# Scratch rows written in eight parts from ScalarE's queue, the convolution's lo pass ordered behind the next pairs, and a reordered beginning

**Trace summary.** One profiled execution on the slowest core, in us unless ns is written; L12 is line 12 of the kernel. 1 busy time (PEld: TensorE's weight loads), 2 busy tenths in 40 slices (PEclk: granted clock), 3 DMA queues, 4 the chain that ended last, 5 costly groups with the idle time before them and its releaser, 6 DMA issues.

```text
span 1738.4 us, 22782 instructions
## 1 busy us (share of the span) xinstructions
PE 1508.1 (87%) x8624; PEld 747.6 (43%) x8624; DVE 1255.2 (72%) x1785; ACT 577.5 (33%) x896; POOL 329.6 (19%) x209
## 2 busy tenths in 40 slices
PE   3237888867888876788999999999999999999998
PEld 2225666543333334343444444444444444444443
DVE  4338999857999999866758568478477487586544
ACT  2336777742222221333223223232233233232221
POOL 2225666654544541000000000000000000000000
PEclk9768999997999997899999999999999999999999
DMA  6773443304111110201101002002011011000001
GB/s 226 175 179 111 120 141 104 105 22 109 32 35 31 31 31 1 73 0 37 37 1 48 26 1 71 4 11 62 0 35 39 2 37 37 1 1 1 25 25 49
DMA packets 59976, 90.16 MB, mean 52 GB/s; under 512 B 4660, under 2 KB 37940, under 8 KB 59352
## 3 DMA queue, kind: packets, MB, share of 16 engines
q1 hardware_dynamic: 56816, 80.25, 16.3%
q10 hardware_dynamic: 3048, 8.41, 1.5%
HBM read 61.31 MB, written 27.26 MB: 51 GB/s over the span
## 4 chain that ended last, share of the span: by engine, by line
PE 53%; DVE 5%; ACT 1%; issue 0%; DVEq 0%; ACTq 0%
PE ff_p_gate L1267 18%; PE ff_p_down L1283 17%; PE ff_p_up L1267 17%; DVE ff_w_lo L1166 1%; DVE ff_hidden L1394 0%; DVE ff_gated L1391 0%; DVE weights L854 0%; DVE ctx_transposed L1370 0%; DVE ff_tanh_arg L1386 0%; DVE ff_hidden_lo L1399 0%; ACT ff_hidden_hi L1340 0%; ACT ff_tanh L1337 0%; DVE sign_bits L843 0%; DVE ff_stats L882 0%; DVE ff_cubic L1385 0%
## 5 line engine op out<-in xcount | busy, mean ns | idle before, releaser
L1267 PE MATMUL ff_p_gate<-ctx_transposed,norm_t 128*128 128x512 f16 x1024 | 308.8, 383 | 9.0 <-DVE ff_w_lo L1166 5.4
L1267 PE MATMUL ff_p_up<-ctx_transposed,norm_t 128*128 128x512 f16 x1024 | 305.1, 380 | 0.2 <-DVE ff_hidden L1394 0.2
L979 PE MATMUL p_conv<-pairs_hi,toeplitz_halves 128*128 128x512 f16 x640 | 197.0, 382 | 54.3 <-issue 42.0
L1283 PE MATMUL ff_p_down<-norm_t,ff_hidden_hi 128*128 128x512 f16 x512 | 194.7, 380 | 3.2 <-DVE residual L1364 3.0
L1267 PE MATMUL ff_p_gate<-ctx_transposed,ff_w_lo 128*128 128x512 f16 x512 | 196.4, 384 | 0.0
L1283 PE MATMUL ff_p_down<-ff_w_lo,ff_hidden_hi 128*128 128x512 f16 x512 | 194.8, 380 | 0.0
L1283 PE MATMUL ff_p_down<-norm_t,ff_hidden_lo 128*128 128x512 f16 x512 | 194.7, 380 | 0.0
L1267 PE MATMUL ff_p_up<-ctx_transposed,ff_w_lo 128*128 128x512 f16 x512 | 194.0, 379 | 0.0
L1332 ACT ACTIVATE ff_cubic<-ff_p_gate 128x512 f32<-128x512 f32 x128 | 76.3, 596 | 349.0 <-PE ff_p_gate L1267 349.0
L1385 DVE TENSOR_SCALAR ff_cubic<-ff_cubic 128x512 f32<-128x512 f32 x128 | 54.5, 426 | 184.8 <-ACT ff_cubic L1332 184.3
L343 POOL TENSOR_TENSOR p_lo<-p,p_hi 128x512 f16<-128x512 f32 x128 | 152.9, 1199 | 164.2 <-ACT p_hi L572 163.8
(11 more groups left out here) (145 smaller groups left out, 2480.7 us busy)
## 6 DMA issues: line engine op xcount, KB each, us to landing
qk_rows<-qk SPq DMA_DIRECT2D x96, 128.0 KB, 2.0
qk_stacked<-qk_rows SPq DMA_DIRECT2D x64, 192.0 KB, 2.7
codes<-packed SPq DMA_DIRECT2D x16, 768.0 KB
code_scales<-scales SPq DMA_DIRECT2D x16, 768.0 KB
toeplitz_rows<-norm_t SPq DMA_DIRECT2D x1, 10240.0 KB, 54.2
toeplitz_halves<-toeplitz_rows SPq DMA_DIRECT2D x32, 256.0 KB, 3.1
ctx_natural<-ctx_natural_in ACTq DMA_DIRECT2D x8, 512.0 KB, 3.7
ctx_transposed<-ctx_t ACTq DMA_DIRECT2D x4, 1024.0 KB, 6.4
```

Of the source, the lines that this page charges most:

```text
L979: last = nc.tensor.matmul(pY[r][:, c * PAIRS:(c + 1) * PAIRS], toe[:, g % TR, half, cols], v_[:, g % KR, pairs_of], start=(n == 0), stop=( ...
L1267: last = nc.tensor.matmul(bank[:], w[:, r, hc // 2, third, e, cols], x_[:, q, e, tokens], start=(m == 0), stop=(m == 11))
L1283: last = nc.tensor.matmul(pD[t][:], h_[:, k % 2, tile], w[:, r, hc // 2, 2, hc % 2, :], start=(hc == 0 and m == 0), stop=(hc == HC - 1 and ...
```

**Timings so far.**

| | before |
|---|---|
| time, median of 3 (lowest to highest) | 1742.17 us (1740.71 to 1742.28) |
| the profiled execution: its time / its span | 1740.31 us / 1738.4 us |
| TensorE busy | 1508.1 us, 87% |
| VectorE busy | 1255.2 us, 72% |
| ScalarE busy | 577.5 us, 33% |
| GpSimd busy | 329.6 us, 19% |
| mean granted clock of TensorE | 0.957 |

**Computes.**

```python
x = x + _L0_attn_ref(_layernorm(x, axis=-1), ...)      # 16 heads of 32, latent width 128
x = x + _L0_xattn_ref(_layernorm(x, axis=-1), L0_xattn_k, fside_S2_0, ctx_2048, ctx_2048, 8)
x = x + _L0_ffn_ref(_layernorm(x, axis=-1), ...)       # 512 -> 4096 -> 512, tanh gelu
...
# _L0_xattn_ref: 32 kernels k, one for each group of 8 positions
kv = vr[:, :, :, None, :] * x2r[:, :, None, :, :]      # 8 x 8 pairs of positions
y = causal convolution of kv with k along the last axis (length 512) + kv * skip
out = jnp.einsum('bhijl,bhil->bhjl', y, x1r)
```

**Patch.** The scratch is written in eight transfers of four kernels each, issued from ScalarE's queue at steps m = 12, 20, ..., 68, instead of one transfer from SP's queue at step 3. GpSimd's lo pass of position group g waits until the pairs of group g + 1 are done, and VectorE issues the pairs one group further ahead. Three memsets of GpSimd move behind the first rstd, and the halves of some weights and of the bias are made earlier on ScalarE and VectorE.

```diff
+ROW_PARTS = 8
...
             def _(sp):
-                    if m == 3:
-                        sp.wait_ge(s_klo, 1)
-                        sp.dma_start(t_rows[:, :, 0:2 * T_PAD],
-                                     k_halves.rearrange("g h w -> g (h w)").unsqueeze(1).to_broadcast([XG, P, 2 * T_PAD])
-                                     ).then_inc(s_rows, 16)
...
             def _(pool):
-                pool.memset(v_lo[:], 0.0)
                 written(pool.memset(units[:], C_SCALE))
-                written(pool.memset(bias_rows[2 * DH:, :], 0.0))
-                pool.memset(stack[3 * DH:3 * DH + 1, :, 1], MAX_SCALE).then_inc(s_const, 1)
-                pool.wait_ge(s_const, 1)
+
+                def rest_of_constants():
+                    written(pool.memset(v_lo[:], 0.0))
+                    written(pool.memset(bias_rows[2 * DH:, :], 0.0))
+                    pool.memset(stack[3 * DH:3 * DH + 1, :, 1], MAX_SCALE).then_inc(s_const, 1)
+                    pool.wait_ge(s_const, 1)
...
                         power(ve, rstd, s_var, s_rstd, b)
+                        if b == 0:
+                            rest_of_constants()
...
             def _(act):
+                def write_rows(n):
+                    if n == 0:
+                        act.wait_ge(s_klo, 1)
+                    of = slice(n * XG // ROW_PARTS, (n + 1) * XG // ROW_PARTS)
+                    act.dma_start(t_rows[of, :, 0:2 * T_PAD],
+                                  k_halves[of].rearrange("g h w -> g (h w)").unsqueeze(1).to_broadcast(
+                                      [XG // ROW_PARTS, P, 2 * T_PAD])).then_inc(s_rows, 16)
...
                     if b == B // 2 and t == 0:
-                        act.wait_ge(s_rows, 16)
+                        act.wait_ge(s_rows, 16 * ROW_PARTS)
...
                 halves_of_weights(0, wc_hi, wc32, WC_SCALE)
+                halves_of_weights(1, wqk_hi, wqk32, WD_SCALE)
+                bias_high()
                 for m in steps:
                     if m == -17:
-                        halves_of_weights(1, wqk_hi, wqk32, WD_SCALE)
-                        bias_high()
                         halves_of_weights(2, wv_hi, wv32, WD_SCALE)
...
                         if b + 2 < B:
                             load_ctx(b + 2)
+                    if m % 8 == 4 and 0 <= m // 8 - 1 < ROW_PARTS:
+                        write_rows(m // 8 - 1)
...
             def _(dve):
-                    if m == -15:
                         half_of_weights(2, wqk_lo, wqk32, wqk_hi, WD_SCALE)
+                    if m == -17:
                         bias_low()
                         dve.wait_ge(s_tab, 16)
                         nc.vector.tensor_copy(ident_bf[:], ident)
+                    if m == -12:
                         half_of_weights(5, wv_lo, wv32, wv_hi, WD_SCALE)
...
                 def _(pool):
                     for g in range(XG):
                         pool.wait_ge(s_kvhi, g + 1)
+                        pool.wait_ge(s_kv, min(g + 2, XG))
                         nc.gpsimd.tensor_tensor(kv_lo[:, g % KR], kv32[:, g % 2], kv_hi[:, g % KR],
                                                 ALU.subtract).then_inc(s_kvlo, 1)
...
                     pairs(0)
                     pairs(1)
+                    pairs(2)
                     for g in range(XG - 1):
-                        if g + 2 < XG:
-                            pairs(g + 2)
+                        if g + 3 < XG:
+                            pairs(g + 3)
```

More of the change, by code:

```diff
@@ L954, in _ @@
                 def _(sp):
-                    sp.wait_ge(s_rows, 16)
+                    sp.wait_ge(s_rows, 16 * ROW_PARTS)
                     for g in range(XG):
```

**Estimate beforehand.** Attention was taken as bound by the eight slow parts queued ahead of batch 4's context, the convolution by full VectorE: 1742 + 161 to 195 - 44 gave 1859 to 1893 us. Predicted 1870 us, range 1690 to 1905; slower 0.60.

**After the run.** New time over old: 1.134, so slower.

The changed kernel takes 1974.34 us (median; 1972.25 to 1977.32) against 1741.82 us before: a ratio of 1.134 (95% interval 1.132 to 1.136). It is slower by 232.5 us. The profiled execution has a span of 1972.5 us (before: 1738.4) and a mean granted clock of 0.891 (before: 0.957).

The account below looks back on a forecast made before the run.

Parts of the forecast that it names:

- a part is not an eighth: Scratch write in attention: a part takes 50 to 54 us, eight in a row on one queue 400 to 434 us.
- the reason given: Scratch write: limited by its source, 32 partitions; a part reads 4, each still sending its 320 KB at its old rate.
- the path on which the parts act: Attention: batch 4's context queues behind the last part, so head 93 comes at 458 to 492 us, attention ends 161 to 195 later.
- parts of 25 us: Scratch write: if four engines each kept today's 13 GB/s, a part would take 25 us and the sum be about 1715 us.
- the convolution: Convolution: lo pass behind the pairs saves 1.6 us per position, bounded by TensorE; 44 us over some 28 positions.
- The beginning: Kernel start: GpSimd's memsets behind the first rstd and earlier weight halves gain 8 us, an estimate.
- the best case: Whole kernel: parts spread over all engines, 7 us each, interleaved with SP's queue, all three gains count: 1640 us.
- the 50 us stall: Attention: stacking transfers stand behind the scratch write in SP's queue, ScalarE idles 49.8 us; removing this gains 50 us.

**Why the prediction was right in its direction and wrong in its size.**

**The main cause.** The time rose from 1742 to 1974 us because each of the eight parts holds four kernels from adjacent SBUF partitions. Such a part sends at some 24 GB/s and takes about 54 us, where an eighth of the whole write's 54.2 us would be 7. With the four kernels of a part taken 8 partitions apart, and with them other rows of the scratch, the kernel took 1692.0 us (a single run); with 16 copies of all 32 kernels in each part it took 1674.1 us; with the single write put back alone it took 1689.8 us. The choice of rows in a part is thus worth the whole loss.

**Right: a part is not an eighth.** The prediction read from the profile that the whole write moved 210 GB/s where loads had moved 326, took its source for the limit, and gave a part 50 to 54 us. The trace after shows 1.05 MB in 43 us, some 54 us for a part. The Trainium skill, "SBUF — State Buffer", "Door 1: The DMA port swizzle", has adjacent groups of four partitions behind one port and a measured 27.6 GB/s for partitions 0..3. The trace comes near it: 24 GB/s over the 43 us, or 27 GB/s if four engines each send a 2,560-byte packet in the measured 375 ns; with the four partitions on what that section counts as four ports, a packet took 108 ns.

**Half right: the reason given.** The prediction let each partition keep its own rate. That cannot be: four partitions spread 8 apart sent 77 GB/s. What fits the runs is that adjacent partitions share one way out, and that it is full. Both reasons give some 50 us here, so that the number came out was luck.

**Wrong: the path on which the parts act.** The step that failed is that the heads run on beside the parts: the prediction had eight parts in a row on one queue from 58 us on, and let them hold the kernel only at head 93, which needs the context of batch 4 queued behind the last part. That put head 93 at 458 to 492 us and attention's loss at 161 to 195 us. The length of a part was about right; the overlap was not there. Each part held up SP's transfers that stack q and k: their 128 KB writes took 42 us instead of 4. The small maximum rows that TensorE needs stand behind them in SP's queue, and TensorE waited 295 us for these between 66 and 540 us, in 16 waits (57.4 us in 6 before). So eight heads, some 18 us of attention before, passed for each part. The step that issues the next part is one of theirs: the parts were issued 59.4 us apart, 70.2 to 485.7 us, 54 us of it the part itself. Behind the last part the kernel stood at head 76 and not at 93, at 544.8 us (before: 265.8), and head 93 came at 581.7 us. Attention ended 279 us later, 84 to 118 more than forecast. The forecast range, up to 1905 us, was built on the overlap.

**A sum that does not follow.** For parts of 25 us the prediction gave 1715 us. By its own terms eight such parts from 58 us on would end at 258 us, before head 93 was due, and cost nothing; where the 1715 comes from is not said, and no run had parts of that length.

**Right: the convolution.** Forecast 44 us, measured 44.9 (276.0 to 231.1 us). With GpSimd's lo pass behind the next pairs, the pairs take 2.28 us instead of 3.85 and a group 6.66 us instead of 8.24. The same page of the Trainium skill, "SBUF — State Buffer", under "Who interferes with whom", says that a VectorE operation with two SBUF inputs and a GpSimd operation that reads SBUF exclude each other. The trace agrees: the pairs lost 1.6 us where the lo pass still had 1.7 us to run, and the weighing (one input in PSUM) took 1.21 us beside it in both kernels.

**The beginning: right in sum, in part by luck.** Forecast 8 us, measured 7.8: with the single write put back alone, the convolution started at 391.6 us instead of 399.4. But only 3.9 us of it are there when that write is issued (51.4 us instead of 55.3); the rest came later in attention, and no run shows from what.

**Too hopeful: the best case.** For parts at full speed the forecast said 1640 us, all of the 50 us stall gained. With parts that land in 8.3 us the kernel took 1674.1 us: only 15.7 us less than with the single write. TensorE still waited 35.1 us for the stacked rows, in short pieces, where with the single write it waited 53.6 us.

**Open.** Whether SP's writes wait at the four DMA engines or at the full way out of SBUF was not tried; both are freed together when the four partitions are spread. The trace speaks for the engines: under the first part three quarters of SP's three writes passed by 91 us, and the last quarter, as much as four of 16 engines carry, took until 118 us. Also open is whether the slow side is the source or the scratch: taking the kernels 8 partitions apart moved their rows in the scratch apart too.

**What to carry to other kernels.**

Split an SBUF-to-DRAM transfer along the axis that keeps all source partitions in each piece (here: fewer copies of all kernels, 8.3 us for 1280 KB), not along the partitions (54 us); and if pieces must hold few partitions, take them apart from each other (17 us). A slow transfer on another engine's queue is not out of the way: it can hold the small transfers that the critical path waits for, so reckon with most of its length (here 42 of 54 us) for a small write that it meets. When a piece is issued by a step of the loop that it stalls, the loop runs at the pace of the pieces.

**What the runs showed that was not expected.**

A 1.3 MB transfer that keeps less than a quarter of the DMA engines busy (22.4% of them) held three 128 KB writes on another queue for some 42 us, although the two queues were seen moving packets side by side (888 packets of SP's queue in the same 43 us). Three quarters of the writes were done after 15 us; the last 0.10 MB of 0.39 MB took another 27 us.

A backed-up queue also holds the engine that issues: in the changed kernel, one issue of a load of the context from ScalarE's queue took 14.1 us (0.38 as the median before), and ScalarE's next instruction, the q and k halves, waited for it.

```profile
491.68 14.11 ACTq L511 DMA_DIRECT2D ctx_natural<-ctx_natural_in  x1
505.88 0.60 ACT L551 ACTIVATE qk<-p_use 128x512 f16<-128x512 f32 x1 [13.58 <-issue]
```

The granted clock fell with the idle time: it was 0.54 to 0.71 in five stretches of 40 us under the parts, the lowest of them near the level of 1.2 GHz, and 0.96 again once the heads ran without a part (560 to 600 us).
